# The shared feed-forward moved into the attention loop, and routed rows gathered through a table, on one Trainium2 core

## The chip, the cores and the metric

One core of a Trainium2 chip runs the whole block. The metric is the time of one execution on the device in microseconds (us); the figure for a kernel is the median of its runs. One execution per kernel is also recorded by the hardware profiler, and all durations below come from such a record.

## The reference

A transformer block with adaptive layer norm over 2 x 2048 tokens of width 256, all in float32, with sliding-window attention (16 heads of 16, window 128) and a mixture of eight experts beside one shared feed-forward:

```
mod = silu(c) @ wmod                        # sa, ca, ga, sb, cb, gb per batch element
h = layernorm(x) * (1 + ca) + sa
x = x + ga * (window_attention(h @ Wq.T, h @ Wk.T, h @ Wv.T) @ Wo.T)
h = layernorm(x) * (1 + cb) + sb
shared = (gelu(h @ w1s) * (h @ w2s)) @ w3s  # 256 -> 1024 -> 256, every token
idx = argmax(h @ Wg)                        # one of 8 experts per token
routed = (gelu(h @ W1[idx]) * (h @ W2[idx])) @ W3[idx]
out = x + gb * (shared + routed)
```

## The kernel before

Every float32 product is made from a high part (float32r) and a low part (the rest): three matmuls stand for one, `lo x hi`, `hi x lo`, `hi x hi` (`products`, L483 to L485; in the second feed-forward matrix L1404 to L1406). The low part always costs a copy on ScalarE (high) and a subtraction on VectorE (low).

The kernel has four stages, one after the other, and inside a stage each engine has its own program in a fixed order, tied together by semaphores.

1. **Set-up and projection** (`setup`, `project`): modulation rows, layer norm, Q, K and V, written to DRAM.
2. **Attention** (`attend`): 32 chunks of 128 queries. A chunk has four steps, one for each four heads ("quad"), so there are 128 steps. In a step TensorE transposes the probabilities of one quad (L886), makes the scores of a later one (L874) and weighs the values with an earlier one (24 small matmuls, L915 to L920). VectorE joins the two windows (L748) and takes the row maxima (L753), four heads at a time. ScalarE makes the exponentials (L688) and the float16 high half of the transposed probabilities (L729). The low half is made in two ways: in even quads VectorE subtracts (`low`, L758); in odd quads TensorE makes the transposes again, subtracts the high half with a matmul by minus the identity (`leave_rest`, L893 and L895), and ScalarE copies the result (L712). For this the transposed probabilities have two PSUM banks, `pt_ps`. GpSimd masks the half of the window before (L627). Once per chunk the heads are normalised (L765, L767, L773), projected (L931), added to x (L780), normalised again, and multiplied by `Wg`.
3. **Routing** (`route`): the best expert of each token, and by counting its row in the order of experts.
4. **Feed-forward tiles** (`experts`): tiles of 256 rows on one path, `body`, for all of them: 16 shared tiles in the order of tokens, then routed tiles by expert (20 in this data, two or three for each expert). In a tile TensorE makes the gate and up products of eight slices of 128 hidden columns, then transposes the rows of the next tile (`transpose_h(i + 1)`, L1376), then makes the down products into `y_ps`. ScalarE makes gelu (L1296) and `a_hi` (L1291), VectorE the product `a` (L1326) and `a_lo` (L1320). While a shared tile runs, GpSimd scatters its rows by indirect DMA (L1239) into two DRAM tensors sorted by expert, so a routed tile loads contiguous rows: SyncE asks for the next tile's `rows` (L1127) as soon as `rows` is transposed, and for `x_rows` (L1218). At a tile's end VectorE scales `y` by the gate and adds x (L1362), and GpSimd scatters the result to the output. In the first tile of an expert the next expert's weights are split into high and low, and after it GpSimd loads 3 MB for the expert after that (L1135).

L115 is a tiny GpSimd instruction that stands after each GpSimd wait.

Of the kernel before, what the change touches and what calls it, by code (L numbers as in the profile page):

```python
# [24 lines left out]
I32 = mybir.dt.int32  # L25
# [19 lines left out]
SORTED = (TILES_MAX + 1) * TILE  # L45
XROW = D + 2
# [8 lines left out]
LOOPED = ((3, 15), (19, 28))  # L55
# [21 lines left out]
class Tensors:  # L77


    def __init__(self, nc, stack):  # L80
        self.nc, self.stack = nc, stack

    def sb(self, name, shape, dtype=F32):
        return self.stack.enter_context(self.nc.sbuf_tensor(name, shape, dtype))
# [4 lines left out]
    def sem(self, name):  # L89
        return self.stack.enter_context(self.nc.semaphore(name))  # L90
# [27 lines left out]
def setup(nc, g, dram, t):  # L118
# [5 lines left out]
    wqkv = g.raw[:, KD * (6 * D + B * P):KD * (9 * D + B * P)].rearrange("p (k n) -> p k n", k=KD)  # L124
    zeros = g.zeros
    number = t.sb("number", [P, CHUNKS], I32)
    col_ps = g.rows_ps
# [4 lines left out]
    def sync(sp):  # L132
# [8 lines left out]
        for m in range(2, 4):  # L141
# [3 lines left out]
        sp.dma_start(g.wo[:], dram["wo"].rearrange("(k p) n -> p k n", p=P)).then_inc(g.wo_in, 16)  # L145
# [4 lines left out]
                     zeros[:, 0:1, 0:P].broadcast_to([P, 8, P])).then_inc(g.pad_out, 16)  # L150
        sp.dma_start(dram["v"][0:P, :].rearrange("p (a b) -> p a b", a=2),
                     zeros[:, 0:2, 0:H * VROW // 4].rearrange("p a b -> p a b").bitcast(BF16)
                     ).then_inc(g.pad_out, 16)
# [13 lines left out]
    def pool_later(pool):  # L167
        order = OwnOrder(pool, pool_own, 6)
        order(nc.gpsimd.memset(zeros[:], 0.0))
        order(nc.gpsimd.tensor_copy(g.identb[:], g.ident[:]))  # L170
        order(nc.gpsimd.memset(g.mask[:], 0.0))
        order(nc.gpsimd.memset(g.minus[:], 0.0))
        order.step(nc.gpsimd.memset(g.pick[:], 1.0))

        order.step(nc.gpsimd.iota(number[:, 0:SUB], pattern=[[P, SUB]], base=T, channel_multiplier=1))
        order.step(nc.gpsimd.tensor_copy(zeros[:, :, D], number[:, 0:SUB]))
        pool.sem_inc(zeroed, 1)

        order.step(nc.gpsimd.iota(number[:], pattern=[[P, CHUNKS]], base=0, channel_multiplier=1))
        order(nc.gpsimd.tensor_copy(g.x[:, :, D], number[:]))  # L180
        for b in range(B):
            order(nc.gpsimd.memset(g.x[:, b * CHUNKS // B:(b + 1) * CHUNKS // B, D + 1:XROW], float(b)))
        for head in range(2):
            order(nc.gpsimd.memset(g.mask[:, head * 256:head * 256 + P], MASKED))
        order(nc.gpsimd.affine_select(
            out=g.minus[:], in_=g.minus[:], compare_op=ALU.not_equal, fill=-1.0, base=0,
            pattern=[[-1, P]], channel_multiplier=1))
# [53 lines left out]
def load_tokens(sp, g, dram, m, u):  # L241

    sp.dma_start(g.x[:, ds(m * SUB, SUB), 0:D],
# [3 lines left out]
def project(nc, g, dram, t, columns, weights):  # L247
# [14 lines left out]
    h_ps = g.o_ps[:].rearrange("p (k t) -> p k t", k=KD)  # L262
    qk_ps = g.s_ps
    v_ps = g.pt_ps[:].rearrange("p u (s d) -> p u s d", s=SUB)
# [21 lines left out]
    def sync(sp):  # L286
        def body(n, u, k, last):
# [10 lines left out]
            if last is not None and last >= STEPS - 3:  # L298
                c = last - (STEPS - 3)
                if c == 0:  # L300
                    sp.wait_ge(g.pad_out, 32)
# [45 lines left out]
    def scalar(act):  # L347
# [13 lines left out]
        def body(n, u, k, last):  # L361
# [12 lines left out]
            nc.scalar.activation(v_rows[:, u, :, :, 0:HD], v_ps[:, u].rearrange("p c (h d) -> p c h d", h=H),  # L374
# [4 lines left out]
    def vector(dve):  # L379
        def take_stats(m, u, k, passed):  # L380
# [3 lines left out]
            for c in range(SUB):  # L384
                order(nc.vector.bn_stats(stats[:, u, c], g.x[:, ds(m * SUB + c, 1), 0:D].rearrange("p a d -> p (a d)")))
# [7 lines left out]
        def normalise(m, u):  # L393
            dve.wait_ge(s["rstd_ready"], m + 1)
            for c in range(SUB):
                last_ins = nc.vector.tensor_scalar(
                    xn[:, u, c], g.x[:, ds(m * SUB + c, 1), 0:D].rearrange("p a d -> p (a d)"),
# [18 lines left out]
        def body(n, u, k, last):  # L416
# [8 lines left out]
            for half in range(2):  # L425
                last_ins = nc.vector.tensor_tensor(
                    qk[:, u, 1, 2 * half:2 * half + 2].rearrange("p m t -> p (m t)"), qk_ps[:, u, half],
# [6 lines left out]
                v_ps[:, u].rearrange("p c (h d) -> p c h d", h=H), v_rows[:, u, :, :, 0:HD],  # L434
# [7 lines left out]
    def tensor(pe):  # L442
# [13 lines left out]
        def body(n, u, k, last):  # L456
# [4 lines left out]
            for m in range(4):  # L461
                products(nc, qk_ps[:, u, m // 2, (m % 2) * TILE:(m % 2 + 1) * TILE],
# [3 lines left out]
            for c in range(SUB):  # L466
                cols = slice(c * P, (c + 1) * P)
                last_ins = products(nc, v_ps[:, u, c],
# [37 lines left out]

def attend(nc, g, dram, t, p_sems):
# [6 lines left out]
    neg_max = t.sb("neg_max", [P, RING, 4])  # L514
    probs = t.sb("probs", [P, RING, 4, P])
    pt = t.sb("pt", [P, RING, 2, 4, P], F16)
    pt_prev = t.sb("pt_prev", [P, RING, 2, 4, P], F16)
    v_minus = t.sb("v_minus", [P, RING, H * VROW], BF16)
    wo_gated = t.sb("wo_gated", [P, B, KD, D])
# [9 lines left out]
    newt = t.sb("newt2", [P, 1])  # L529
    xn = t.sb("xn2", [P, D])  # L530
    h = t.sb("h2", [P, RING, D])
    h_t = t.sb("h2_t", [P, KD, P])
    s_ps, pt_ps, o_ps, rows_ps = g.s_ps, g.pt_ps, g.o_ps, g.rows_ps
    h_out = [t.sem(f"h_out{r}") for r in range(RING)]
    zero_out, gates_own, wo_ready = t.sem("zero_out"), t.sem("gates_own"), t.sem("wo_ready")
    names = ("scored", "joined_ready", "max_ready", "exp_done", "p_transposed", "hi_done", "even_lo_done", "rest_left",
# [3 lines left out]
             "h_t_ready", "logits_done", "logits_used", "pool_own", "rows_done", "rows_used")  # L540
    s = {n: t.sem("a_" + n) for n in names}
    last_n = QUADS * CHUNKS

    def chunks(body, eng):


        c = 0
        for first, after in LOOPED + ((CHUNKS + 3, None),):
            while c < first:
                body(c, c % RING, c // RING, c // (CHUNKS // B))  # L550
                c += 1
            if after is not None:
                with eng.Fori(0, (after - first) // RING) as k:
                    for v in range(RING):
                        body(first + v + RING * k, (first + v) % RING, k + (first + v) // RING, first // (CHUNKS // B))
                c = after

    def within(c, back=0, ahead=0):


        return not isinstance(c, int) or back <= c < CHUNKS + back - ahead

    def live(n):

        return not isinstance(n, int) or 0 <= n < last_n
# [4 lines left out]
    def quad(p):  # L570

        return s_ps[:, p % 2].rearrange("p b (h w t) -> p (b h) w t", h=2, w=2)


    def sync(sp):
        for u in range(2):
            sp.wait_ge(g.qk_out[u], 16 * (STEPS // 2 + 1))
            sp.wait_ge(g.v_out[u], 16 * (STEPS // 2 + 1))

        def pad(name, width, c):  # L580

            rows = dram[name].rearrange("(a s p) d -> p a s d", p=P, s=SUB)
            sp.dma_start(rows[:, :, c], g.zeros[:, c:c + 1, 0:width].broadcast_to(
                [P, SORTED // TILE, width])).then_inc(zero_out, 16)

        def body(c, r, turn, batch):
            if within(c, ahead=RING):
                sp.wait_ge(s["scored"], QUADS * (c + 1))
                load_queries_and_keys(sp, g, dram, c + RING, r)
            if within(c, ahead=RING - 1):  # L590
                if not (isinstance(c, int) and c == 0):
                    sp.wait_ge(s["pv_done"], QUADS * c + 3)
                load_values(sp, g, dram, c + RING - 1, (r + RING - 1) % RING)
            if within(c, back=3):

                sp.wait_ge(s["h_ready"], c - 2)
                sp.dma_start(dram["h_rows"][ds((c - 3) * P, P), :], h[:, r, :]
                             ).then_inc(h_out[r], 16)
            if isinstance(c, int) and c < 2:
                pad("h_sorted", D, c)  # L600
            if isinstance(c, int) and CHUNKS - 3 <= c < CHUNKS - 1:
                pad("x_sorted", XROW, c - (CHUNKS - 3))
            if isinstance(c, int) and c == CHUNKS - 1:
                load_weights(sp, g, dram["w1s"], dram["w2s"], dram["w3s"], g.shared_in)

        chunks(body, sp)
        for r in range(RING):
            sp.wait_ge(h_out[r], 16 * ((CHUNKS - 1 - r) // RING + 2))
        sp.wait_ge(zero_out, 16 * 2 * SUB)

    def pool(pool):

        for name, n in (("exp_done", 3), ("p_transposed", 2), ("even_lo_done", 1), ("odd_lo_done", 1), ("pv_done", 3), ("o_used", 2),
                        ("att_transposed", 1), ("logits_used", 1)):
            pool.sem_inc(s[name], n)
        for r in range(RING):
            pool.sem_inc(h_out[r], 16)
        OWN = 9

        def select_prev(c, p, n, slot):  # L620

            pool.wait_ge(s["odd_lo_done" if p % 2 else "even_lo_done"], 2 * c + p // 2 + 1 + 1)
            pool.wait_ge(s["pv_done"], n + 1)
            if not (isinstance(n, int) and n == 0):
                pool.wait_ge(s["prev_done"], n)
# [16 lines left out]
        def rstd_rest(c):  # L642
# [7 lines left out]
            nc.gpsimd.tensor_tensor(minus_mean[:], g.zeros[:, 0, 0:1], newv[:], ALU.subtract  # L650
# [3 lines left out]
        def modulate(c, r, turn, batch):  # L654

# [904 lines left out]
```

## Time and profile before

| | us |
|---|---|
| median of 3 runs | 1137.8 (1137.71 to 1142.28) |
| profiled execution, its own time | 1138.68 |
| its span, first to last instruction | 1136.9 |

TensorE is busy for 1041.9 us of the span (92%), VectorE for 777.0 (68%), ScalarE for 634.2 (56%), GpSimd for 518.2 (46%). Busy time of TensorE counts overlapping matmuls as one stretch, and the end of a matmul is modelled, so the distance between two starts is the better measure of what a matmul costs.

### The profile page before, as it was taken

The page shows a single profiled execution, that of the slowest core. Times are in us where ns is not written, and L with a number is a line of the kernel's source. Part 1 is how long each engine was busy: PE and PEld are TensorE (multiplying, and loading weights), DVE is VectorE, ACT ScalarE, POOL GpSimd, SP SyncE. Part 2 cuts the span into 40 slices and gives each one's busy share as a digit, 9 for nine tenths or more (in the row PEclk, how much of TensorE's full clock was granted, in tenths as well). Part 3 has the DMA queues.
Part 4 walks back from the last instruction along what each step waited for, and adds up shares of the span by engine and source line. Part 5 has one row for each costly group of instructions (what it writes and reads, how often), then busy time and mean ns, then how long its engine had stood idle before and what let it go on. Part 6 is the DMA issues. An engine that isn't in the chain of part 4 may idle for free.

```text
span 1136.9 us, 32417 instructions
## 1 busy us (share of the span) xinstructions
PE 1041.9 (92%) x10824; PEld 959.3 (84%) x10825; DVE 777.0 (68%) x1833; ACT 634.2 (56%) x1638; POOL 518.2 (46%) x1186
## 2 busy tenths in 40 slices
PE   5997889999999999628999999999999999999995
PEld 5886577777777777518999999999999999999995
DVE  5995698898888898475454454446676677576653
ACT  4664678888788888425343343335354455355432
POOL 5663268788787888752332233232213223122101
PEclk9998899999999999859999999999999999999998
DMA  6998996676666767803411111111414432342110
GB/s 188 315 315 294 347 329 198 195 210 192 191 196 198 206 194 228 261 26 146 157 46 46 46 56 37 46 56 39 149 57 155 151 133 82 145 140 73 44 52 28
DMA packets 153314, 169.51 MB, mean 149 GB/s; under 512 B 9632, under 2 KB 142752, under 8 KB 153248
## 3 DMA queue, kind: packets, MB, share of 16 engines
q1 hardware_dynamic: 141728, 129.83, 37.6%
q0 software_dynamic: 11520, 38.84, 9.2%
q8 instruction: 36, 0.59, 0.2%
q14 instruction: 30, 0.25, 0.1%
HBM read 113.56 MB, written 55.08 MB: 148 GB/s over the span
## 4 chain that ended last, share of the span: by engine, by line
PE 52%; DVE 1%; DMA 1%; issue 0%; POOL 0%; ACT 0%; POOLq 0%; DVEq 0%
PE gu_ps L485 11%; PE gu_ps L483 11%; PE gu_ps L484 11%; PE y_ps L1404 6%; PE y_ps L1405 6%; PE y_ps L1406 6%; PE e_h_ps L1376 1%; DMA w_raw<-in_W 1%; DVE w_lo L1333 1%; DVE a_lo L1320 0%; POOL out_dram L1239 0%; POOL w_raw L1135 0%; DVE a L1326 0%; ACT w_hi L1304 0%; DVE gated_y L1355 0%
## 5 line engine op out<-in xcount | busy, mean ns | idle before, releaser
L483 PE MATMUL gu_ps<-e_h_hi,w_lo 128*128 128x256 f32 x1152 | 320.2, 278 | 4.9 <-DVE a L1326 3.0
L485 PE MATMUL gu_ps<-e_h_hi,w_hi 128*128 128x256 f32 x1152 | 319.4, 277 | 0.0
L484 PE MATMUL gu_ps<-e_h_lo,w_hi 128*128 128x256 f32 x1152 | 319.2, 277 | 0.0
L115 POOL TENSOR_TENSOR scrap<-scrap 128x1 f32<-128x1 f32 x339 | 71.5, 212 | 512.8 <-DVE x_rows L1362 354.2
L1296 ACT ACTIVATE gelu<-gu_ps 128x256 f32<-128x256 f32 x288 | 110.0, 382 | 323.4 <-PE gu_ps L485 323.4
L483 PEld LDWEIGHTS gu_ps<-e_h_hi,w_lo 128*128 128x128 f32 x1152 | 216.8, 188 | 6.2 <-DVE a L1326 3.2
L1326 DVE TENSOR_TENSOR a<-gelu,gu_ps 128x256 f32<-128x256 f32 x288 | 120.7, 419 | 146.2 <-ACT gelu L1296 144.8
L484 PEld LDWEIGHTS gu_ps<-e_h_lo,w_hi 128*128 128x128 f32 x1152 | 217.0, 188 | 0.0
L485 PEld LDWEIGHTS gu_ps<-e_h_hi,w_hi 128*128 128x128 f32 x1152 | 216.9, 188 | 0.0
L1404 PE MATMUL y_ps<-w_hi,a_lo 128*128 128x256 f32 x576 | 162.8, 283 | 0.5 <-DVE a_lo L1320 0.5
L1405 PE MATMUL y_ps<-w_lo,a_hi 128*128 128x256 f32 x576 | 159.4, 277 | 0.0
L1406 PE MATMUL y_ps<-w_hi,a_hi 128*128 128x256 f32 x576 | 159.3, 277 | 0.0
L688 ACT ACTIVATE probs<-s_ps,neg_max 128x128 f32<-128x128 f32 x512 | 146.7, 381 | 19.3 <-DVE neg_max L753 18.2
L627 POOL TENSOR_SCALAR_AFFINE_SELECT pt_prev<-pt 128x1024 f16<-128x1024 f16 x128 | 140.1, 1095 | 0.0
L1291 ACT ACTIVATE a_hi<-a 128x256 fp32r<-128x256 f32 x288 | 119.0, 413 | 13.5 <-DVE a L1326 10.4
L1320 DVE TENSOR_TENSOR a_lo<-a,a_hi 128x256 fp32r<-128x256 f32 x288 | 121.0, 420 | 4.2 <-ACT a_hi L1291 0.8
L1404 PEld LDWEIGHTS y_ps<-w_hi,a_lo 128*128 128x128 f32 x576 | 108.2, 188 | 0.9 <-DVE a_lo L1320 0.9
L1406 PEld LDWEIGHTS y_ps<-w_hi,a_hi 128*128 128x128 f32 x576 | 108.3, 188 | 0.0
L1405 PEld LDWEIGHTS y_ps<-w_lo,a_hi 128*128 128x128 f32 x576 | 108.3, 188 | 0.0
L915 PE MATMUL o_ps<-v_win,pt 128*128 128x49 bf16 x512 | 81.7, 184 | 22.1 <-DVE inverse_sums L767 19.3
L748 DVE COPY_PREDICATED s_ps<-pick,s_ps 128x512 f32<-128x512 uint32 x128 | 87.5, 683 | 10.7 <-PE s_ps L874 10.7
L753 DVE TENSOR_REDUCE neg_max<-s_ps 128x4 f32<-128x512 f32 x128 | 88.5, 691 | 4.4
(204 smaller groups left out, 2663.8 us busy)
## 6 DMA issues: line engine op xcount, KB each, us to landing
k_stack<-qk_scratch SPq DMA_DIRECT2D x128, 256.0 KB, 3.7
w_raw<-in_W POOLq DMA_DIRECT2D x24, 1024.0 KB, 7.4
qk_scratch<-qk_hilo SPq DMA_DIRECT2D x16, 1024.0 KB, 4.7
q_stack<-qk_scratch SPq DMA_DIRECT2D x128, 128.0 KB, 3.5
v_win<-v_scratch SPq DMA_DIRECT2D x32, 400.0 KB, 5.0
x_sorted_scratch<-zeros SPq DMA_DIRECT2D x2, 3225.0 KB, 15.8
v_scratch<-v_rows SPq DMA_DIRECT2D x16, 400.0 KB, 2.9
h_sorted_scratch<-zeros SPq DMA_DIRECT2D x2, 3200.0 KB, 13.7
```

The lines of the kernel that those rows point to most:

```text
L483: nc.tensor.matmul(out, l_lo, r_hi, start=(i == 0), stop=False)
L484: nc.tensor.matmul(out, l_hi, r_lo, start=False, stop=False)
L485: last = nc.tensor.matmul(out, l_hi, r_hi, start=False, stop=(i == n - 1))
L627: nc.gpsimd.affine_select(out=pt_prev[:, slot].rearrange("p s h t -> p (s h) t"), in_=pt[:, slot].rearrange("p s h t -> p (s h) t"), compa ...
L688: ins = nc.scalar.activation(probs[:, slot, i], quad(p)[:, i, 1], ACT.Exp, bias=neg_max[:, slot, i:i + 1])
L1291: nc.scalar.activation(a_hi[:, j], a[:, j % 3], ACT.Copy).then_inc(s["a_hi_done"], 1)
L1296: nc.scalar.activation(gelu[:, j % 2], gu_ps[:, j % 4, 0:TILE], ACT.Gelu).then_inc(s["gelu_done"], 1)
L1320: nc.vector.tensor_tensor(a_lo[:, j], a[:, j % 3], a_hi[:, j].bitcast(F32), ALU.subtract).then_inc(s["a_ready"], 1)
L1326: nc.vector.tensor_tensor(a[:, j % 3], gelu[:, j % 2], gu_ps[:, j % 4, TILE:2 * TILE], ALU.mult).then_inc(s["mul_done"], 1)
L1404: nc.tensor.matmul(out, a_lo[:, k, cols], w_hi, start=(k == 0), stop=False)
L1405: nc.tensor.matmul(out, a_hi[:, k, cols], w_lo, start=False, stop=False)
L1406: ins = nc.tensor.matmul(out, a_hi[:, k, cols], w_hi, start=False, stop=(k == KF - 1))
```

## The change

The 16 shared tiles leave stage 4. Their work is laid into the attention loop, one slice of 128 hidden columns per step, from step 20 on (`FIRST_TILE = 5 * QUADS`): 12 gate and up matmuls, 6 down matmuls, gelu, `a`, `a_hi`, `a_lo`. The loop is written out over 38 chunks (152 steps), of which 128 have attention and 128 have a shared slice, 108 of them both. To make room in PSUM, scores go by half quads through three banks (so `join` and `max` run twice as often on half as much), the transposed probabilities have one bank, and gate and up have one. All low halves are made by VectorE; `leave_rest`, L712 and `minus` go. The shared weights and the first expert's are split inside the loop (`SPLIT_AT`, `SPLIT_NEXT`). Stage 3 goes: experts are chosen in five batches inside the loop, and GpSimd scatters token numbers (4 bytes each) into a DRAM `table` with a region of 4096 for each expert. x with attention and the shared part is stored once, to `x_mid`. In stage 4 only routed tiles are left; each loads its 256 token numbers from `table`, and GpSimd gathers its rows of `h_rows` and `x_mid` by indirect DMA. `rows`, `x_rows`, `index` and `index_x` have one buffer each.

```diff
+FIRST_TILE = 5 * QUADS
+LAST_CHUNK = CHUNKS + 5
+ROUTED = ((0, 8), (8, 16), (16, 24), (24, 28), (28, 32))
+SPLIT_AT = tuple(2 * QUADS + n for n in (0, 1, 3, 4, 6, 7, 9, 10))
+SPLIT_NEXT = tuple(35 * QUADS + n for n in range(8))
...
     def vector(dve):
+        def join_and_max(hq):
+            n, a = divmod(hq, 2)
+            dve.wait_ge(s["scored"], hq + 1)
+            windows = half_scores(hq)
             nc.vector.copy_predicated(windows[:, :, 1], pick, windows[:, :, 0]).then_inc(s["joined_ready"], 1)
...
+        def low(n):
             dve.wait_ge(s["hi_done"], n + 1)
+            nc.vector.tensor_tensor(flat(pt[:, n % RING, 1]), pt_ps[:], flat(pt[:, n % RING, 0]),
+                                    ALU.subtract).then_inc(s["odd_lo_done" if n % 2 else "even_lo_done"], 1)
...
+        for k, c, p in steps():
+            i, j = tile_step(k)
+            f = k - FIRST_TILE
+            if 2 * k + 3 < HALVES:
+                join_and_max(2 * k + 3)
+            if tile_step(k - 1)[0] is not None:
+                low_product(f - 1)
+            if p in (0, 2) and inside(c, 1):
+                sum_parts(c - 1, p // 2)
+            if p == 3 and inside(c, 3):
+                keep_logits(c)
+            if live(k):
+                low(k)
+            if 2 * k + 4 < HALVES:
+                join_and_max(2 * k + 4)
+            if p in (0, 2) and inside(c, 1):
+                divide(c - 1, p // 2)
...
+            if i is not None:
+                product(f)
...
+            if f >= KF + 1 and (f - 1) % KF == 0 and f // KF <= STEPS:
+                add_shared(f // KF - 1)
...
     def tensor(pe):
+        for k, c, p in steps():
+            if live(k):
+                transpose_probs(k)
+            if 2 * k + 4 < HALVES:
+                scores(2 * k + 4)
...
+            if i is not None:
+                gate_and_up(i, j)
...
+            if live(k - 2):
+                weigh(k - 2)
+            if 2 * k + 5 < HALVES:
+                scores(2 * k + 5)
+            for kk in range(KF):
+                if kk < KF - 2 and tile_step(k - 2) == (i, kk) and i is not None:
+                    down(i, kk)
+                if kk >= KF - 2 and f >= KF and f % KF == 0 and f // KF <= STEPS:
+                    down(f // KF - 1, kk)
...
             def _(sp):
+                def body(i, slot, nxt, e, first):
+                    at = sp.snap(sp.to_reg(e * T + (i - first) * TILE))
+                    sp.wait_ge(s["index_free"], i)
+                    sp.sem_inc(s["index_asked"], 1)
+                    load_index(sp, at)
...
             def _(pool):
+                pool.wait_ge(s["index_in"], 16)
+                gather("h_rows", index, rows, "rows_in")
...
+                gather("x_mid", index_x, x_rows, "x_in")
+                pool.wait_ge(s["rows_in"], SUB * 16)
+                apart_on_pool(nc, g, 8).then_inc(s["index_free"], 1)
+                load_next_weights(pool, 1)
+
+                def body(i, slot, nxt, e, first):
+                    pool.wait_ge(s["index_in"], 16 * (i + 1))
+                    pool.wait_ge(s["h_transposed"], i)
+                    apart_on_pool(nc, g, 9)
+                    gather("h_rows", index, rows, "rows_in")
+                    pool.wait_ge(s["x_ready"], i)
+                    apart_on_pool(nc, g, 10)
+                    for c in range(SUB):
+                        nc.gpsimd.indirect_dma_start(
+                            out=dram["out"][:, :],
+                            out_offset=bass.IndirectOffsetOnAxis(ap=index_x[:, c:c + 1].bitcast(U32), axis=0),
+                            in_=x_rows[:, c, :], in_offset=None).then_inc(s["x_rows_out"], 16)
+                    pool.wait_ge(s["x_rows_out"], SUB * 16 * i)
+                    apart_on_pool(nc, g, 11)
+                    nc.gpsimd.tensor_copy(index_x[:], index[:]).then_inc(s["index_x_ready"], 1)
                     pool.wait_ge(s["index_x_ready"], i + 1)
+                    apart_on_pool(nc, g, 12)
+                    gather("x_mid", index_x, x_rows, "x_in")
+                    pool.wait_ge(s["rows_in"], SUB * 16 * (i + 1))
+                    apart_on_pool(nc, g, 13).then_inc(s["index_free"], 1)
                     if nxt is not None and (not isinstance(nxt, int) or nxt + 1 < E):
                         pool.wait_ge(s["lo_split"], nxt + 1)
+                        apart_on_pool(nc, g, 14)
                         load_next_weights(pool, nxt + 1)
...
             def _(pe):
                 def transpose_h(i):
-                    pe.wait_ge(s["rows_in"], 16 * (i + 1))
+                    pe.wait_ge(s["rows_in"], SUB * 16 * i)
...
                     transpose_h(i + 1)
-                    pe.wait_ge(s["y_used"], i + 1)
+                    pe.wait_ge(s["y_used"], i)
```

In `gather`, each tile issues two indirect DMAs of 128 rows. In a step p of a chunk VectorE also adds to x and takes statistics (p = 1), and takes the variance and the low part of h (p = 2).

## Rows read from the trace of the kernel before

**Rows 1.** Five stretches: length, busy time of each engine, clock, DMA share, GB/s.

```profile
110.40:182.00 71.60, 63.92 (x746) 45.34 (x746) 54.56 (x116) 49.26 (x141) 33.77 (x75) 0.93 1.00 321
182.00:467.00 285.00, 268.99 (x4008) 214.15 (x4006) 248.02 (x622) 245.31 (x691) 230.31 (x559) 1.00 0.71 204
467.00:510.10 43.10, 13.46 (x97) 8.84 (x93) 25.40 (x54) 11.14 (x14) 25.34 (x57) 0.60 0.29 96
510.10:785.20 275.10, 271.62 (x2368) 270.63 (x2368) 137.33 (x325) 104.25 (x281) 84.97 (x176) 0.99 0.20 69
785.20:1125.20 340.00, 339.58 (x2960) 339.00 (x2960) 225.06 (x496) 163.24 (x396) 76.58 (x144) 1.00 0.30 102
```

**Rows 2.** Timeline of TensorE in one chunk: start, length, instruction, idle before it.

```profile
304.01 0.60 PE L893 MATMUL pt_ps<-ident,probs 128*128 128x128 f32 x4
...
305.59 0.18 PE L915 MATMUL o_ps<-v_win,pt 128*128 128x49 bf16 x1 [0.77 <-DVE inverse_sums L767]
```

**Rows 3.** Timeline of TensorE in one shared tile: first, middle, next tile's first.

```profile
701.13 0.28 PE L483 MATMUL gu_ps<-e_h_hi,w_lo 128*128 128x256 f32 x1
...
712.01 0.60 PE L1376 MATMUL e_h_ps<-ident,rows 128*128 128x128 f32 x4
...
717.91 0.28 PE L483 MATMUL gu_ps<-e_h_hi,w_lo 128*128 128x256 f32 x1
```

**Rows 4.** Timeline of VectorE, in the chunk of rows 2 and in a routed tile.

```profile
303.33 0.69 DVE L753 TENSOR_REDUCE neg_max<-s_ps 128x4 f32<-128x512 f32 x1
303.94 0.41 DVE L780 TENSOR_TENSOR x_res<-rows_ps,x_res 128x256 f32<-128x256 f32 x1
...
851.12 0.41 DVE L1326 TENSOR_TENSOR a<-gelu,gu_ps 128x256 f32<-128x256 f32 x1
851.45 0.41 DVE L1320 TENSOR_TENSOR a_lo<-a,a_hi 128x256 fp32r<-128x256 f32 x1
...
855.80 0.69 DVE L1362 TENSOR_TENSOR x_rows<-x_rows,gated_y 128x512 f32<-128x512 f32 x1
```

**Rows 5.** Timeline at a routed tile's end: the next tile's first matmul, GpSimd.

```profile
854.74 0.28 PE L483 MATMUL gu_ps<-e_h_hi,w_lo 128*128 128x256 f32 x1
...
856.58 0.19 POOL L115 TENSOR_TENSOR scrap<-scrap 128x1 f32<-128x1 f32 x1 [11.41 <-DVE x_rows L1362]
...
857.31 0.99 POOL L1239 DMA_INDIRECT out_dram<-x_rows,index_x  x1
858.61 0.97 POOL L1239 DMA_INDIRECT out_dram<-x_rows,index_x  x1 [0.31 <-issue]
861.10 0.59 POOL L115 TENSOR_TENSOR scrap<-scrap 128x1 f32<-128x1 f32 x2 [1.52 <-DMA out_dram<-x_rows,index_x]
```

**Rows 6.** DMA view, one load of 2 KB: KB each, us from issue to landing.

```profile
cond<-in_c SPq DMA_DIRECT2D x1, 2.0 KB, 1.9
```

**Rows 7.** Timeline of GpSimd after routing, two windows there, DMA view of 495 to 530.

```profile
508.45 2.63 POOL L1135 DMA_DIRECT2D w_raw<-in_W  x3 [8.34 <-issue]
...
513.27 0.99 POOL L1239 DMA_INDIRECT h_sorted_scratch<-rows,index_h  x1 [0.30 <-issue]
...
518.00:519.00 1.00, 0.82 (x7) 0.62 (x6) 0.00 (x0) 0.00 (x0) 0.00 (x0) 1.00 1.01 406
519.00:520.00 1.00, 0.00 (x0) 0.00 (x0) 0.00 (x0) 0.43 (x1) 0.00 (x0) 1.00 0.31 123
...
h_sorted_scratch<-rows,index_h POOLq DMA_INDIRECT x4, 4.7
```

**Rows 8.** Timeline of TensorE around two idle stretches, and a window after its last matmul.

```profile
510.11 0.58 PE L483 MATMUL gu_ps<-e_h_hi,w_lo 128*128 128x256 f32 x1 [1.49 <-DVE e_h_lo L1315]
513.25 0.28 PE L485 MATMUL gu_ps<-e_h_hi,w_hi 128*128 128x256 f32 x1
521.79 0.38 PE L483 MATMUL gu_ps<-e_h_hi,w_lo 128*128 128x256 f32 x1 [2.97 <-DVE a L1326]
1127.50:1128.00 0.50, 0.00 (x0) 0.00 (x0) 0.00 (x0) 0.00 (x0) 0.42 (x1) 0.61 0.00 0
```

More of the change, by code:

```diff
@@ L44 @@
 TILES_MAX = T // TILE + E
-SORTED = (TILES_MAX + 1) * TILE
-XROW = D + 2
 EPS = 1e-5
@@ L578, in sync @@
             sp.wait_ge(g.v_out[u], 16 * (STEPS // 2 + 1))
[L580 to L588, printed above, removed]
+        sp.sem_inc(s["stores_landed"], 1)
@@ L1125, in load_rows @@
-def load_rows(sp, g, dram, source, at):
-    sp.dma_start(g.rows[:], dram[source][ds(at, TILE), :].rearrange("(s p) d -> p s d", p=P)
-                 ).then_inc(g.rows_in, 16)
-def load_weights(eng, g, w1, w2, w3, done):
+            if q == 1:
+                pe.wait_ge(p_sems["hi_ready"], STEPS)
+            at_least(pe, s["rows_used"], q - 1)
+            for kd in range(KD):
+                ins = nc.tensor.matmul(g.bank[6 if b else 7][:], g.cond_wide[:, kd, b, :],
+                                       g.wmod[:, kd, 2 * D + half * 512:2 * D + (half + 1) * 512],
+                                       start=(kd == 0), stop=(kd == KD - 1))
@@ new lines, in down @@
+        def down(i, kk):
+            if kk == 0:
+                if i == 0:
+                    pe.wait_ge(p_sems["v_rest_ready"], STEPS + 2)
+                at_least(pe, s["y_used"], i)
+            pe.wait_ge(s["a_ready"], KF * i + kk + 1)
+            w_hi, w_lo = weights(g, 0, 2, kk, slice(0, D), D)
+            for b in range(SUB):
+                cols = slice(b * P, (b + 1) * P)
+                out = y_ps[:, b * D:(b + 1) * D]
+                nc.tensor.matmul(out, g.a_lo[:, kk, cols], w_hi, start=(kk == 0 and b == 0), stop=False)
+                nc.tensor.matmul(out, g.a_hi[:, kk, cols], w_lo, start=False, stop=False)
+                ins = nc.tensor.matmul(out, g.a_hi[:, kk, cols], w_hi, start=False,
+                                       stop=(kk == KF - 1 and b == SUB - 1))
+            ins.then_inc(s["y_step"], 1)
@@ new lines, in rank @@
+        def rank(b):
+            c0, c1 = ROUTED[b]
+            n = c1 - c0
+            pe.wait_ge(s["chosen"], 2 * (b + 1))
+            out = rows_ps[:, D:D + n * E].rearrange("p (c e) -> p c e", e=E)
+            nc.tensor.matmul(out, g.ahead[:], onehot[:, c0:c1], start=True, stop=False)
+            for m in range(n - 1):
+                nc.tensor.matmul(out[:, m + 1:], g.ones[:],
+                                 onehot[:, c0 + m:c0 + m + 1].broadcast_to([P, n - 1 - m, E]), start=False, stop=False)
+            nc.tensor.matmul(out, g.ones[:], g.held_before[:, b:b + 1].broadcast_to([P, n, E]),
+                             start=False, stop=True).then_inc(s["ranked"], 1)
@@ L1255, in body @@
[L1255 to L1273 removed]
+                            out=out[:, c, :], out_offset=None, in_=dram[name][:, :],
```

1204 lines of the change are left out of this document (612 added, 592 removed).

## The prediction

> **What bounds the kernel now.** I read the page first: TensorE is busy for 92% of the span, and the chain that ended last is almost only TensorE. Then the windows by stage [rows 1]. In the 340 us of routed tiles and the 275 us of shared tiles TensorE does not pause: a tile is 16.78 us, 10.88 of them gate and up [rows 3], and nothing else can be seen. In the attention stretch (27 chunks, 108 steps, in 285 us: 10.56 a chunk, 2.64 a step) TensorE is busy for 269, VectorE for 248, ScalarE for 245, GpSimd for 230: four engines near their limit, TensorE nearest. Its timeline shows one wait of 0.77 in a chunk [rows 2], so dense work of 9.79. Between 467 and 510 TensorE is mostly idle. So there are two questions: can the loop take the shared work into its gaps, and do the routed tiles keep TensorE as full as now when their rows come by another way?
>
> **The loop, steps 20 to 127.** Removed from TensorE: `leave_rest`, twice per chunk, 304.01 to the idle's start at 304.82 less the modelled tail of the last matmul, about 0.7 each [rows 2]. Left: 9.79 - 1.4 = 8.4 per chunk, 2.10 per step. Added: an eighth of a shared tile, 16.78 / 8 = 2.10 [rows 3]; the transposes in it stand for the switches between kinds of work. Sum 4.20. VectorE: an instruction on 256 elements takes a place of 0.33, on 512 elements 0.61 [rows 4]. Join and max by halves are four of 0.33 and two drains of about 0.12, 1.56; `low` in every step 0.61; `a` and `a_lo` 0.66. What is left of its present 9.2 us per chunk [rows 1] after joins, maxima and two `low` (6.5) is 2.7, or 0.67 per step; adding the shared part and the low part of h comes to 0.25. Sum 3.75, under TensorE. ScalarE now has 2.27 per step [rows 1]; gelu and `a_hi` add two instructions on 256 elements and L712 goes, so it stays under 3. GpSimd has 2.13 and gets 32 small scatters. TensorE stays the bound. Its wait now is 7.9% of its dense work; if it stays as it is (0.19 per step) a step is 4.39, if it grows with it 4.53. I take 4.45: 108 x 4.45 = 481 us. Bounds: 4.20 without any wait; 5.2 if in each step two VectorE instructions of 0.41 [rows 4] come between TensorE's pieces because transposed probabilities and gate/up have one bank each. In program order 2.2 us of other matmuls lie between gate and up of one step and of the next, so I leave this to a rival.
>
> **Steps 0 to 19 and 128 to 151.** The first 20 steps take 71.6 now [rows 1]. VectorE's step there is 3.75 - 0.66 = 3.1 against 2.64, +9, half of the modulation matmuls move ahead of the first scores, and eight splits of weights come: 80 (72 to 90). In the last 24, TensorE has 12 gate/up matmuls (1.36), waits for gelu and product (0.4 each), then goes on: about 2.4 a step, 58 (52 to 66). Then blocks change, the index is loaded (1.9, [rows 6]), two gathers are issued and land (3.8, [rows 5]), h is transposed and split: 11 (8 to 20). The present tail and routing (43.1) and the shared tiles (275.1) go [rows 1].
>
> **The routed tiles.** The matmuls are the same: 340 us. But the order on GpSimd is new, and it has one buffer at each place. At the end of tile i-1 (`x_ready`, 855.80 + 0.69 = 856.49, which is 1.75 after the first matmul of tile i at 854.74) GpSimd must, one after the other:
> - scatter the output: first issue 0.44 later (the 0.73 from 856.58 to 857.31 without the copy, and 0.09 ahead of it), the second 1.30 behind, landed 2.49 after that [rows 5]: 4.23;
> - copy the index and issue the gather of `x_mid`: 0.73 to the first issue, as from 856.58 to 857.31, then 1.30 and 0.97: 3.00;
> - free the index: about 0.25;
> - wait for the next index, which SyncE may only now ask for: nearest row 1.9 [rows 6], with issue 2.1 (up to the 2.49 of an indirect one);
> - issue two gathers of `rows` (0.4 + 1.30) and let them land (2.49): 4.19.
>
> Sum 13.8 us after `x_ready`, 15.5 after the tile's first matmul. TensorE wants these rows for `transpose_h(i + 1)` at 10.88 [rows 3], before its down products. Now they come early, because SyncE asks for them a tile ahead. Queued behind the waiting transposes are the 48 down products, then the whole next tile. It is the same in each tile, since the next chain starts with the next `x_ready`: 4.6 us of stall. The gathers are not in this trace; I price them by the scatters of the same 128 rows. Bounds: 1 us less or more for each landing (3 in the chain).
>
> In six tiles it is worse: GpSimd asks for 3 MB of weights after the first tile of experts 0 to 5, ahead of the gather. The trace has such a pair [rows 7]: weights asked for at 508.45, the DMA share 1.01 up to 519 and 0.31 after; the four scatters of that stretch have a median of 4.7 between two usual ones (2.4) and two of about 7, so the one of 513.27 landed near 520.2, 11.8 after the weights' issue. Chain: 4.23 + 3.00 + 0.25, 0.4 to the first issue, 11.8: 19.7, or 21.4 after the tile's first matmul, a stall of 10.6. Of the 20 tiles the first has its rows in time: 13 x 4.6 + 6 x 10.6 = 123 us.
>
> The Trainium skill has another price for those weights: DMA: Bandwidth & Descriptors, section "Anatomy of one DMA — SWDGE (gpsimd) path", fits a GpSimd transfer by 2.0 us plus its bytes over 436 GB/s. By it (an estimate) three of 1 MB would be through in about 9.2 us, and the sum below would be some 12 us less; the trace's 11.8 is for the same thing and is used.
>
> The clock. TensorE idle for 3.1 us (to 521.79) kept its granted clock of 1.00; after its last matmul, which ended at about 1125.2, the clock was 0.61 in the window from 1127.5, on the way to half [rows 1, 8]. A stall of 4.6 or 10.6 is longer than both, so I take it that the clock falls to 1.2 GHz. Coming back, the matmuls from 510.11 to 513.25 ran at half: 3.1 us in which half the work was done, 1.5 lost [rows 8]. 19 x 1.5 = 29 us; without a fall 0.
>
> The end: 1136.9 - 1125.2 = 11.7 now, plus 4 for a gather and an index that nobody needs.
>
> **Sum.** Against the profiled execution (span 1136.9, own time 1138.68, so 1.8 around it; this is 0.9 over the median): 110.4 as now + 80 + 481 + 58 + 11 + 340 + 123 + 29 + 16 = 1248, with 1.8: 1250. The loop gives back about 52 us, and the routed tiles take 152. Shared tiles and attention are both TensorE's, so overlapping them saves only the gaps.
>
> **Rivals.**
> *The gathers are in time* (faster). Were the chain under 9.1 us in each tile, and the gathers not behind the weights, both stalls and clock would go: 1250 - 152 = 1098. It decides at a chain of about 9: then the normal stalls are gone, the six are near 6, and the sum is near 1140. For it: the gathers are unseen, and GpSimd is busy for only 77 of 340 us [rows 1]. Against: that time lies at the wrong end of the tile, and its parts are all rows.
> *The loop's step is 5.2*, by the two VectorE instructions above: 1250 + 81 = 1331. For it: VectorE at 3.75 has little slack, and p = 1 and p = 2 are heavier than the mean. Against: the cover of 2.2 us.
> *Half the stall price*: landings 1 us shorter (13 x 3 + 6 x 1 = 45 less) and no fall of the clock (29): 1176. This bounds the forecast below.
>
> **Chances.** Forecast as it stands, 1175 to 1300: 0.63. Slow loop, 1300 to 1350: 0.20. Gathers in time or nearly: 0.17, of which 0.12 end faster, 0.03 within 0.5% (about what a measurement of this kernel can tell from no change), 0.02 slower. So 0.12 / 0.03 / 0.85. The range runs from 1165 to 1340 us, which leaves out the faster cases and the end of the slow ones.
>
> **What would show it.** Right: in the routed stretch TensorE's idle time stands before the transposes of the next tile's rows, ended by an indirect DMA into `rows`, some 4 to 5 us in most tiles and about 10 in six; the period of a tile is 22 to 24 us; the granted clock falls inside tiles; the stretch is near 490 us. In the loop a step takes 4.3 to 4.6 us, TensorE is over 90% busy and VectorE near 85%. Wrong: transposes with no idle before them, a gather that lands within 9 us of `x_ready`, or a loop whose longest waits are TensorE's for VectorE.

## The result: 1517 us, slower by a third

The changed kernel takes 1517.2 us (median of 4 runs, 1511.2 to 1519.8). The kernel before, run beside it, takes 1139.9 (1137.7 to 1142.3). The ratio is 1.330, with a 95% interval of 1.325 to 1.336. The forecast was 1250, and the range ended at 1340. The profiled execution has a span of 1514.9 and an own time of 1516.5. From here on spans and stages are those of profiled executions.

The page of the changed kernel: busy time of TensorE and ScalarE, and TensorE's granted clock in 40 slices.

```profile
PE 1201.8 (79%) x10474; PEld 1089.5 (72%) x10475; DVE 873.9 (58%) x2197; ACT 895.5 (59%) x1807; POOL 569.1 (38%) x1163
...
PEclk9996789898899989899988989789788798887987
```

The windows by stage, with the columns of [rows 1]: steps 0 to 19, steps 20 to 127, the last steps with the handover, the routed tiles, the end.

```profile
109.50:202.80 93.30, 78.82 (x650) 57.40 (x651) 77.43 (x177) 54.03 (x143) 38.75 (x77) 0.66 0.66 209
202.80:888.70 685.90, 580.56 (x5743) 505.25 (x5743) 446.64 (x1172) 589.95 (x1097) 264.81 (x590) 0.90 0.33 82
888.70:971.40 82.70, 56.75 (x456) 51.98 (x454) 36.11 (x101) 25.77 (x60) 23.68 (x47) 0.90 0.18 60
971.40:1498.00 526.60, 395.73 (x2952) 390.75 (x2953) 228.67 (x535) 165.68 (x396) 173.02 (x257) 0.85 0.20 71
1498.00:1514.90 16.90, 1.15 (x10) 0.95 (x8) 1.39 (x2) 0.00 (x0) 4.86 (x9) 0.61 0.10 32
```

| stage | forecast | measured | off by |
|---|---|---|---|
| start | 110.4 | 109.5 | -1 |
| steps 0 to 19 | 80 | 93.3 | +13 |
| steps 20 to 127 | 481 | 685.9 | +205 |
| steps 128 to 151, handover | 58 + 11 | 82.7 | +14 |
| routed tiles | 340 + 123 + 29 | 526.6 | +35 |
| end | 16 | 16.9 | +1 |

Three quarters of the miss lie in the loop. There the engine with the most busy time is ScalarE: 590 of 686 us, 5.46 per step where the forecast had "under 3". The groups of instructions by line show what was not counted:

```profile
L772 ACT ACT_TABLE_LOAD x107 | 137.3, 1283 | 1.9
L720 ACT ACT_TABLE_LOAD x106 | 136.0, 1283 | 1.9
```

The timeline of ScalarE over one step of the loop: start, length, instruction, idle before it.

```profile
440.62 1.28 ACT L772 ACT_TABLE_LOAD   x1
441.91 0.38 ACT L772 ACTIVATE gelu<-bank 128x256 f32<-128x256 f32 x1
442.78 0.42 ACT L785 ACTIVATE a_hi<-a 128x256 fp32r<-128x256 f32 x1 [0.49 <-DVE a L873]
443.21 1.28 ACT L720 ACT_TABLE_LOAD   x1
444.51 0.62 ACT L720 ACTIVATE probs<-bank,neg_max 128x128 f32<-128x128 f32 x2
445.02 0.60 ACT L761 ACTIVATE pt<-bank 128x512 f16<-128x512 f32 x1
445.50 0.64 ACT L720 ACTIVATE probs<-bank,neg_max 128x128 f32<-128x128 f32 x2
446.16 1.28 ACT L772 ACT_TABLE_LOAD   x1
```

Before, exponentials and gelus lay in different stages, and the tables were exchanged once between them. Now gelu and exponential alternate in each step, so ScalarE loads a table twice per step, 2.57 us, in 273 us of loads altogether. Its step here is 5.54 us long (440.62 to 446.16) with 0.49 of idle time in it. The lower granted clock of TensorE in the loop (0.90) is a possible cause of its own; run 1 tests it.

In the routed tiles the picture is the one that was forecast. The timeline of TensorE and of GpSimd around one wait:

```profile
1404.57 0.19 POOL L122 TENSOR_TENSOR scrap<-scrap 128x1 f32<-128x1 f32 x1 [12.13 <-DVE x_rows L1427]
1404.91 1.01 POOL L1334 DMA_INDIRECT out_dram<-x_rows,index_x  x1
...
1409.41 1.00 POOL L1312 DMA_INDIRECT x_rows<-x_mid_scratch,index_x  x1
...
1413.98 0.32 POOL L122 TENSOR_TENSOR scrap<-scrap 128x1 f32<-128x1 f32 x1 [2.08 <-DMA index<-table_scratch]
1414.44 0.96 POOL L1312 DMA_INDIRECT rows<-h_rows_scratch,index  x1
1415.71 0.95 POOL L1312 DMA_INDIRECT rows<-h_rows_scratch,index  x1 [0.30 <-issue]
...
1418.50 1.11 PE L1438 MATMUL e_h_ps<-ident,rows 128*128 128x128 f32 x4 [4.12 <-DMA rows<-h_rows_scratch,index]
...
1423.04 0.36 PE L1462 MATMUL y_ps<-w_hi,a_hi 128*128 128x256 f32 x1
1423.23 0.28 PE L1460 MATMUL y_ps<-w_hi,a_lo 128*128 128x256 f32 x1
```

From GpSimd's first instruction behind `x_ready` (1404.57) to the transposes (1418.50) pass 13.9 us; the sum of steps gave 13.8 from `x_ready`, which is 0.1 earlier. The matmuls from 1418.50 to 1423.1 run at a granted clock of 0.50, which costs 2.3 us.

### The profile page after: what moved, and what is told of

It reads as the page before. It is cut to its first block and busy times, and to the rows that moved or that the text cites. A ratio compares the mean times of both kernels' runs of the same rounds, so it can differ in the third digit from the quotient of the medians.

```text
span 1514.9 us, 30334 instructions
## 1 busy us (share of the span) xinstructions
PE 1201.8 (79%) x10474; PEld 1089.5 (72%) x10475; DVE 873.9 (58%) x2197; ACT 895.5 (59%) x1807; POOL 569.1 (38%) x1163
## 5 line engine op out<-in xcount | busy, mean ns | idle before, releaser
L122 POOL TENSOR_TENSOR scrap<-scrap 128x1 f32<-128x1 f32 x299 | 71.9, 242 | 573.3 <-DVE x_rows L1427 271.3
L491 PE MATMUL gu_ps<-e_h_hi,w_lo 128*128 128x256 f32 x640 | 182.0, 284 | 3.9 <-DVE a L1397 2.0
L492 PE MATMUL gu_ps<-e_h_lo,w_hi 128*128 128x256 f32 x640 | 181.2, 283 | 0.0
L493 PE MATMUL gu_ps<-e_h_hi,w_hi 128*128 128x256 f32 x640 | 181.2, 283 | 0.0
L720 ACT ACTIVATE probs<-bank,neg_max 128x128 f32<-128x128 f32 x512 | 160.9, 370 | 29.0 <-DVE neg_max L812 26.0
L491 PE MATMUL bank<-s_h_hi,w_lo 128*128 128x256 f32 x512 | 165.3, 323 | 9.0 <-DVE a L873 9.0
L817 DVE TENSOR_TENSOR pt<-bank,pt 128x512 f16<-128x512 f32 x128 | 87.4, 683 | 115.6 <-ACT pt L761 113.0
L492 PE MATMUL bank<-s_h_lo,w_hi 128*128 128x256 f32 x512 | 153.3, 299 | 0.0
L493 PE MATMUL bank<-s_h_hi,w_hi 128*128 128x256 f32 x512 | 152.7, 298 | 0.0
L1038 PE MATMUL bank<-k_stack,q_stack 64*128 64x256 f32 x512 | 141.0, 359 | 1.0 <-issue 1.0
L809 DVE COPY_PREDICATED bank<-pick,bank 128x256 f32<-128x256 uint32 x256 | 107.7, 421 | 17.3 <-PE bank L1038 13.2
L812 DVE TENSOR_REDUCE neg_max<-bank 128x2 f32<-128x256 f32 x256 | 108.7, 424 | 8.8
```

Source lines behind the costliest of these rows:

```text
L122: return nc.gpsimd.tensor_tensor(g.scrap[:, cell:cell + 1], g.scrap[:, 1:2], g.scrap[:, 1:2], ALU.add)
L491: nc.tensor.matmul(out, l_lo, r_hi, start=(i == 0), stop=False)
L492: nc.tensor.matmul(out, l_hi, r_lo, start=False, stop=False)
L493: last = nc.tensor.matmul(out, l_hi, r_hi, start=False, stop=(i == n - 1))
L720: ins = nc.scalar.activation(probs[:, slot, head], half_scores(hq)[:, i, 1], ACT.Exp, bias=neg_max[:, slot, head:head + 1])
L809: nc.vector.copy_predicated(windows[:, :, 1], pick, windows[:, :, 0]).then_inc(s["joined_ready"], 1)
```

## The experiments

Unless it says otherwise, a time is the median of 4 runs, and the kernel before stood at 1139 to 1141 us beside each. "An ordinary chunk" is the usual distance between two `xn` instructions (one per chunk): 23.9 us in the changed kernel. The diffs leave out the semaphore updates at the ends of lines. Runs 1, 3, 5, 6 and 8 leave out the gelu of the shared part.

**1. The table loads taken out** (`e1_no_swap`).

```diff
-                nc.scalar.activation(g.gelu[:, f % 2], gu_ps[:, 0:TILE], ACT.Gelu)
+                nc.scalar.activation(g.gelu[:, f % 2], gu_ps[:, 0:TILE], ACT.Copy)
```

> The changed kernel with a plain copy in place of the gelu of the shared tiles (so the shared part is computed without its gelu); the copy has the same shape and needs no table of its own. Theory (table loads): ScalarE loads two tables in each step of the loop, 2 x 1.28 us, and that makes it the bound at 5.3 busy of 6.13 us; without them a step falls to between 4.4 and 4.8, steps 20 to 127 take 475 to 520 us in place of 662, the whole 1330 to 1375. Rival (single banks): gate/up and the transposed probabilities have one bank each, and VectorE's instructions between TensorE's pieces hold a step at 5.2 or more whatever ScalarE does: the whole 1415 or more. Rival (clock): TensorE's lower granted clock in the loop is what costs: no change, 1510 to 1520.

(The 662 us in it cover one chunk too few: steps 20 to 127 take 685.9, a step 6.35 on average.)

Measured: 1428.5 us, ratio to before 1.252 (1.249 to 1.255); steps 20 to 127 take 597.6 without the loads, 88 us less. The copy takes as long as the gelu did (0.38 us), so the loads are what is gone. The gain is smaller than expected (the whole at 1330 to 1375); the total is in the first rival's band (1415 or more), but not for the rival's reason, and the rival on the clock (no change) is out. The windows over four ordinary chunks show TensorE busy nearly without a pause at full clock, not waiting for VectorE:

```profile
402.35:483.87 81.52, 79.62 (x858) 69.06 (x857) 63.41 (x169) 47.17 (x133) 35.42 (x84) 1.00 0.38 112
```

An ordinary chunk is 20.1 us on average, 5.03 per step, and it is TensorE's own work (79.62 busy in 16 steps, 4.98 each): my 4.20 for that work was too little. The timeline of TensorE, where each entry of two matmuls is half a quad's scores:

```profile
470.84 0.49 PE L1038 MATMUL bank<-k_stack,q_stack 64*128 64x256 f32 x2
471.27 0.66 PE L1053 MATMUL bank<-ident,probs 128*128 128x128 f32 x4
471.86 0.50 PE L1038 MATMUL bank<-k_stack,q_stack 64*128 64x256 f32 x2
472.29 0.44 PE L1085 MATMUL bank<-ident,h 128*128 128x128 f32 x2
```

Two matmuls take 0.43 us (470.84 to 471.27). On the timeline of the kernel before, the four of a whole quad take 0.44 (306.54 to 306.98):

```profile
306.54 0.50 PE L874 MATMUL s_ps<-k_stack,q_stack 64*128 64x256 f32 x4
306.98 0.66 PE L886 MATMUL pt_ps<-ident,probs 128*128 128x128 f32 x4
```

Besides, three chunks of this run took 34.3, 28.7 and 36.5 us. The windows over the first of them, and who waited in it (in all, times, longest):

```profile
355.00:360.00 5.00, 4.71 (x53) 4.05 (x53) 4.91 (x12) 2.67 (x9) 2.33 (x4) 1.00 0.44 44
360.00:365.00 5.00, 1.83 (x13) 1.55 (x13) 0.87 (x5) 0.94 (x3) 3.67 (x7) 1.00 0.95 32
365.00:370.00 5.00, 0.00 (x0) 0.00 (x0) 0.00 (x0) 0.00 (x0) 1.69 (x7) 0.61 1.00 17
370.00:375.00 5.00, 1.49 (x7) 1.45 (x7) 0.88 (x3) 0.60 (x1) 0.00 (x0) 0.50 0.88 22
```

```profile
DVE bank L809 <- remote: 13.2, 1, 13.2
ACT pt L761 <- remote: 12.8, 1, 12.8
PEld bank L1091 <- issue: 11.7, 2, 11.0
```

From 367 to 372 no engine works, and the profile names no work that they wait for. From 365 to 370 the DMA engines are busy all the time and move 17 GB/s. From 344.3 to 363.4 GpSimd had issued eight scatters of 128 token numbers of 4 bytes. One load of `v_win` that takes 5.0 us in an ordinary chunk of this run takes 28.9 there.

**2. The rows gathered a tile earlier** (`e2_rows_ahead`), with gelu as it was:

```diff
 def body(i, slot, nxt, e, first):
-    pool.wait_ge(s["index_in"], 16 * (i + 1))
-    pool.wait_ge(s["h_transposed"], i)
+    pool.wait_ge(s["index_in"], 16 * (i + 2))
+    pool.wait_ge(s["h_transposed"], i + 1)
     gather("h_rows", index, rows, "rows_in")
...
-    nc.gpsimd.tensor_copy(index_x[:], index[:])
+    nc.gpsimd.tensor_copy(index_x[:], index_mid[:])
     gather("x_mid", index_x, x_rows, "x_in")
+    nc.gpsimd.tensor_copy(index_mid[:], index[:])
```

> The changed kernel with the rows of a tile gathered one tile earlier: GpSimd asks for the rows of tile i + 2 as soon as those of tile i + 1 are transposed, and a third small index tile keeps the index for x_mid and the output. Theory (GpSimd's chain behind x_ready): the 127.6 us of stalls before the transposes go, and the tiles run at full clock, so up to 59 more: a tile takes 17 to 19 us in place of 26.3, the whole 1330 to 1390. Rival (another wait in its place): the scatter of the output, the gather of x_mid and the index come late in turn, VectorE or the transposes wait for them, and over half of the stall stays: 1440 or more. Rival (clock alone): the stalls go but the clock stays near 0.85: about 1390.

Measured: 1356.7 us, ratio 1.190 (1.188 to 1.192), 160 us less than the changed kernel. Windows in its routed tiles:

```profile
1100.00:1200.00 100.00, 99.94 (x839) 99.72 (x839) 65.16 (x154) 47.83 (x117) 54.72 (x90) 1.00 0.39 139
1200.00:1300.00 100.00, 100.00 (x845) 100.00 (x845) 65.25 (x153) 45.58 (x110) 50.91 (x78) 1.00 0.22 77
```

TensorE has no pause, the clock is 1.00, and a tile takes 17.5 us. Nothing came in place of the removed wait.

**3. Both** (`e12_both`):

> Both edits together (no gelu in the shared tiles, rows a tile ahead). Theory: they lie in different stretches and add up: 1515 less 140 to 185 less 125 to 185, so 1145 to 1250. Rival (one hides the other): more than 1300.

Measured: 1269.3 us, ratio 1.113 (1.109 to 1.118), a little above the band: 1517 less 89 less 160 is 1268. The two add up; the band was too low because it held more for the tables (140 to 185) than they gave in run 1 (89).

**4. Table loads put into the kernel before** (`b2_swap_in_before`):

```diff
                     nc.scalar.activation(flat(pt[:, (r + p) % RING, 0]), pt_ps[:, p % 2], ACT.Copy)
+                    nc.scalar.activation(swap[:, QUADS * r + p:QUADS * r + p + 1], g.eps[:, 0:1], ACT.Gelu)
```

> The kernel before, with one more instruction on ScalarE in each of the 128 steps of its attention loop: a gelu of one column into a tile that nobody reads. Theory (table loads on the path): each step gets two loads, 2.57 us, and ScalarE goes from 2.27 to about 5.0 us per step, over TensorE's 2.64: 128 x 2.4 = 305 more, about 1445. Rival (loads overlap with ScalarE's waits): ScalarE has only 0.4 us of slack in a step, so the least that the loads can cost is some 2.1 per step, 1410; below 1250 the price of the loads would be wrong.

Measured: 1440.7 us in one run, as the theory had it (1445). Its groups by line, and the windows over most of its attention loop:

```profile
L732 ACT ACT_TABLE_LOAD x127 | 162.9, 1283 | 2.3
L689 ACT ACT_TABLE_LOAD x126 | 161.7, 1283 | 1.4
...
L732 ACT ACTIVATE swap<-eps 128x1 f32<-128x1 f32 x128 | 26.0, 203 | 1.4
...
182.00:700.00 518.00, 371.42 (x3790) 294.03 (x3787) 240.49 (x598) 512.66 (x958) 218.03 (x531) 0.73 0.36 103
```

A gelu of 0.2 us makes a chunk 20.6 us long in place of 10.5. TensorE's granted clock falls too, to 0.73, but ScalarE is busy for 512.7 of 518 us, so it is ScalarE that sets the chunk. So the price of the loads holds in a kernel that has nothing else of the change.

**5. The halves of the scores side by side** (`e5_adjacent_scores`, on top of `e12_both`):

```diff
-            if 2 * k + 4 < HALVES:
-                scores(2 * k + 4)
...
+            if 2 * k + 4 < HALVES and not early:
+                scores(2 * k + 4)
+            if 2 * k + 5 < HALVES:
+                scores(2 * k + 5)
             if live(k - 2):
                 weigh(k - 2)
-            if 2 * k + 5 < HALVES:
-                scores(2 * k + 5)
```

> As e12_both, but TensorE issues the two halves of a quad's scores one right behind the other, between gate/up and the weighing (in four steps with routing the first half stays where it was). Theory (halves cost TensorE): the half-quads stand on different rows of the array; in the kernel before four such matmuls took 0.44 us, in e1_no_swap two take 0.43, so apart they cost 0.43 us more in each step; side by side this comes back: 108 x 0.43 = 46 less, 1215 to 1235. Rival (the 0.43 is the price of a change of kind of work, or VectorE's later join takes it back): 1260 or more.

Measured: 1230.4 us, ratio 1.079 (1.078 to 1.081), 39 less. An ordinary chunk falls to 18.5 us. The edit also moves the first half behind gate and up, but the timeline of TensorE shows that it is the pairing that counts, since the four matmuls together take what two took:

```profile
434.79 0.50 PE L1038 MATMUL bank<-k_stack,q_stack 64*128 64x256 f32 x4
435.22 0.20 PE L1075 MATMUL bank<-v_win,pt 128*128 128x49 bf16 x1
```

The trace of the kernel before could have told it. Where a batch element begins, a matmul with the mask stands ahead of each half of the scores, and there two alone take 0.43 (289.86 to 290.29):

```profile
289.86 0.50 PE L874 MATMUL s_ps<-k_stack,q_stack 64*128 64x256 f32 x2
290.29 0.39 PE L871 MATMUL s_ps<-mask,identb 128*128 128x512 bf16 x1
```

**6. The scatters spread out** (`e6_paced_scatters`, on top of `e12_both`):

```diff
-            for _ in range(2):
+            for _ in range(2 if c >= CHUNKS else 1 if k % 2 == 0 else 0):
                 if waiting:
                     scatter_tokens(waiting.pop(0))
```

> As e12_both, but while attention runs GpSimd issues one scatter of 128 token numbers in every second step, not two in each. Theory (scatters crowd the DMA engines): three chunks of e1_no_swap, each after eight scatters in four steps, take 9 to 17 us more than an ordinary one of 20.1, 39.5 in sum; in them the DMA share is 1.0 at some 20 GB/s and no engine works; spread out, this goes: 1225 to 1245. Rival (blocks of instructions come late there whatever the scatters do): 1260 or more.

Measured: 1231.8 us, ratio 1.081 (1.079 to 1.083), 38 less. The three chunks that stalled come after those in which a batch of tokens is ranked, that is, gets its rows in the order of experts; now they take 19.4 us each. In the windows the DMA engines now move over 160 GB/s where there were 17 to 44 in run 1, and TensorE works on:

```profile
355.00:360.00 5.00, 5.00 (x58) 4.48 (x57) 4.83 (x15) 3.31 (x11) 0.61 (x2) 1.00 0.62 166
360.00:365.00 5.00, 5.00 (x58) 4.48 (x57) 3.51 (x10) 2.47 (x8) 4.29 (x13) 1.00 0.80 253
```

**7. All edits but the one on gelu** (`e8_all_but_tables`):

> The changed kernel with rows a tile ahead (e2), adjacent halves of scores (e5) and paced scatters (e6), and with its gelu, so with the table loads. Theory (with its loads ScalarE is the bound of a step): what TensorE saves shows in nothing, only the stalls at the scatters go (20 to 25 us in the changed kernel): 1330 to 1345, against 1357 for e2. Rival (the step is a chain through all engines, in which each saving counts): 46 less on top, 1285 to 1300.

Measured: 1318.3 us, ratio 1.157 (1.155 to 1.159), 38 less than `e2_rows_ahead`. An ordinary chunk is 23.7 to 23.9 us, as in the changed kernel, although TensorE has 1.7 us less to do in it. The windows over two ordinary chunks have ScalarE busy for 44.2 of 47.9 us and TensorE for 40.4:

```profile
463.90:511.80 47.90, 40.35 (x430) 34.66 (x428) 31.59 (x85) 44.17 (x84) 17.82 (x42) 0.96 0.32 95
```

While the loads are there, ScalarE sets the step. The profiled executions differ by 43 us: 32 come in steps 20 to 127 (689 to 657), of which 25 in the three chunks at the scatters, and 8 in the first 20 steps (step 20 begins at 196.0 and not at 204.5), which the expectation had left out.

**8. All edits** (`e7_all_no_gelu`):

> The changed kernel with all four edits at once: no gelu in the shared tiles (a copy in its place), rows a tile ahead, adjacent halves of scores, paced scatters. Theory (four causes in different places, which add up): 1269 less 39 less 38 is 1192, so 1185 to 1200; an ordinary chunk 18.5 us, no chunk over 20 but the three with ranks (25), steps 20 to 127 in 515 to 530 us. Rival (two of them share a stall): 1205 or more.

Measured: 1194.8 us, ratio 1.047 (1.044 to 1.051). The sum holds, in the order in which the edits were added up. The causes are not all separate: against run 7 the table loads are worth 123.5 us (129 in steps 20 to 127), against the changed kernel 89, since with the loads in place the paired scores save nothing in an ordinary chunk (run 7). Steps 20 to 127 take 528.

**9. One part of the change alone, in the kernel before** (`b1_low_halves_alone`):

```diff
-                if p % 2 == 0 and live(k - 1):
-                    leave_rest(k - 1, (r + p + 2) % RING)
...
-                if p % 2 and live(k - 1):
-                    low(k - 1, (r + p + 2) % RING)
+                if live(k - 1):
+                    low(k - 1, (r + p + 2) % RING, 1 - p % 2)
```

> The kernel before with one part of the change alone: low halves of the probabilities by VectorE in every step; the second transposes with the subtraction on TensorE and the copy on ScalarE go, both banks stay. Theory: TensorE falls from 9.8 to 8.4 us of a chunk of 10.56, but VectorE rises from 9.2 by 2 x 0.61 to 10.4 and becomes the bound with the waits that it has: a chunk of 10.6 to 11.4, the whole 1140 to 1165. Rival (TensorE alone sets the chunk): 9.8 a chunk, 1115 to 1125.

Measured: 1167.5 us, ratio 1.025 (1.024 to 1.027), a little over the expected band (1140 to 1165). Windows over 27 chunks (11.6 us each, before 10.56), and the longest wait:

```profile
183.20:497.50 314.30, 265.36 (x3772) 216.16 (x3771) 280.51 (x644) 224.42 (x641) 233.05 (x568) 0.88 0.66 186
...
PE o_ps L909 <- DVE inverse_sums L761: 46.6, 43, 2.0
```

TensorE has less to do and waits longer, for VectorE, and its granted clock falls to 0.88: work was moved from the fullest engine to the next fullest. How much of the loss is the clock's was not separated.

No run beat the kernel before. Of the changed kernel's versions with the whole computation, 1318 is the best.

## Why the prediction was wrong

The direction was right, the size was not. The step that failed is in the loop, as the prediction put it: "gelu and `a_hi` add two instructions on 256 elements and L712 goes, so it stays under 3." ScalarE was priced by its instructions alone. That exponential and gelu need different tables, and that each change between them costs a load, was missed, although the kernel before has such a load in its trace too, at the change from exponentials to gelus:

```profile
509.27 1.28 ACT L1296 ACT_TABLE_LOAD   x1
```

With the loads ScalarE is busy for 5.46 us per step. They are the largest part of the loop's miss and not all of it.

The Trainium skill, ScalarE: Activation LUTs, section "Table sets: the hidden batching unit", has exponential and gelu in different sets and asks to batch calls by set. The trace agrees, with a load at each change. The same page of the Trainium skill, section "What ACT_TABLE_LOAD costs", adds a drain to each load, about 2.66 us in all. Here the next instruction starts 1.30 us after a load does (443.21 to 444.51), so a step pays 2.6 and not 5.3; the measurement decides.

Term by term:

- **Steps 20 to 127, 481 against 686.** Taking parts away one after another gives the pieces: table loads 88 (run 1: 686 to 598), stalls at scatters 42 (run 6: 599 to 557), halves of scores 29 (run 5: 599 to 570). In another order the loads weigh more (129, run 8). What is left in run 8 is 528, 47 over the 481. The four chunks in which a batch is ranked take 25.9, 25.6, 26.2 and 23.4 there, the others 18.6 on average, so 27 more (in each TensorE waits for VectorE's `held`, up to 4.8). The ordinary step is 4.64 where the forecast had 4.45, which makes the other 20. These two were read from the trace and not tested.
- **The order of the bounds.** "TensorE stays the bound" was wrong as long as the loads are there (run 7), and right without them (run 1). VectorE is busy for 4.14 per step where the sum had 3.75, still under both. The sum of 4.20 per step for TensorE held the matmuls, but took the scores from a trace in which four go side by side; issued apart they cost 0.43 more per step.
- **Steps 0 to 19, 80 against 93.** TensorE has a granted clock of 0.66 there, against 0.93 in [rows 1]. Run 5 took 9 us off; the rest was not tested.
- **The routed stalls, 123 against 128.** The 19 waits for `rows` add up to 127.7. Their place was right, and run 2 shows that the chain is the cause. That the price comes so close is in part luck: the six waits behind weights are 9.3 on average (forecast 10.6), the other thirteen 5.5 (forecast 4.6), and the two errors largely cancel. Seven of the thirteen are 4.0 to 5.4, as the chain of rows gave; six are 5.9 to 7.3. In one of these (tile end at 1050.0), where VectorE splits weights, GpSimd's tiny L122 behind the copy of the index takes 1.33 us in place of 0.19; why was not tested.
- **The clock there, 29 against about 49.** I took 1.5 per stall from the start of the shared tiles; in the tile above it is 2.3. The 526.6 less 127.7 of stalls and less 20 tiles of 17.5 (run 2) leave 49, of which TensorE is busy for 46 (395.7 less 350): work at the lower clock. The tiles themselves are 10 us longer than the 340 taken.
- **The rivals.** A slow loop was foreseen with a step of 5.2, put down to VectorE between matmuls in a single bank. In the ordinary chunks of run 1 TensorE does not wait for that. "The gathers are in time" did not happen.
- **The signs.** In the routed stretch they came about as said, but for the length of a tile: 26.3 us on average, not 22 to 24. In the loop TensorE is busy for 85% and VectorE for 65%, not for over 90 and near 85. TensorE's waits there are mostly for VectorE, as the sign of being wrong had it, but VectorE in turn waits most for ScalarE (L817, 113 us in the whole run), which the prediction had far from full.
- **Slips that changed nothing.** By the forecast's own terms the loop gives back 45 us, not "about 52"; the idle time to 521.79 is 2.97, not 3.1 [rows 8]; with 9.2 us for the weights, as in the prediction's estimate from the Trainium skill, the six stalls would be 16 us shorter (6 x 2.6) and not 12.

Why even the repaired loop does not pay: in run 5 a chunk with half a shared tile takes 18.5 us; in the kernel before the same work takes 10.56 [rows 1] and half of 16.78 [rows 3], 18.95. Interleaving two stages that both fill TensorE gains half a microsecond per ordinary chunk, 12 us over 27 chunks. Over the whole loop of run 8, with the chunks that rank, even that is gone: 528 us are 19.6 per chunk.

What stays open is what exactly the engines lack in the stalls at the scatters. That the scatters cause them is shown (run 6). That blocks of instructions come late, over the same DMA engines, would fit the releasers "issue" and "remote"; it was not measured by itself. The trace of run 1 does not decide it, as far as it holds these packets: in the first stall no packet of the instruction queues starts between 350.7 and 380.8, although TensorE goes on at 372.5; in the third, a packet of 16 KB starts at 727.4 and takes 3.3 us (0.9 is usual), before TensorE goes on at 733.1.

## What to carry to other kernels

Before two stages are interleaved, list the functions that ScalarE computes in each: if they need different tables, each change costs a load (1.28 us here), and a loop pays it in every step, which a sum over the instructions of the two stages does not show. Check for each matmul that is moved what ran beside it: here four that took 0.44 us together took 0.86 when they were split. A chain of small DMAs behind one late event can be priced link by link from other DMAs of the same trace; if it is longer than the time to its reader, ask for the data one iteration earlier.

## What was not expected of the hardware

- Two score matmuls on the same 64 rows of the array take 0.43 us, and four on both halves take 0.43 to 0.44. In the kernel before their four weight loads span 0.30, in run 1 two span 0.29.
- With eight scatters of 128 numbers of 4 bytes issued within four steps, the DMA engines stood at a share of 1.0 at 17 GB/s and TensorE, VectorE and ScalarE stopped for 10.7 to 13.2 us (run 1, first stall); one in every second step went by with no stall (run 6).
- Adding one gelu of a single column per step to a loop of exponentials cost 2.5 us per step (10.56 to 20.6 per chunk, run 4).
